# Expert tiles of a Mamba and mixture-of-experts layer: loop written out on two engines, table entries read one at a time, turns three tiles ahead

### What does this kernel compute?

```python
def _L0_ffn_ref(x, gate_w, gate_b, expert_w, expert_b):
    xt = x.reshape(-1, D_MODEL)
    logits = xt @ gate_w + gate_b
    gates = jax.nn.softmax(logits, axis=-1)
    sel = jnp.argmax(gates, axis=-1)
    onehot = jax.nn.one_hot(sel, NUM_EXPERTS, dtype=xt.dtype)
    y_all = jnp.einsum('td,edh->eth', xt, expert_w) + expert_b[:, None, :]
    out = jnp.einsum('te,eth->th', onehot, y_all)
    return out.reshape(*orig_shape[:-1], D_OUT)

xn = _layernorm(x, axis=-1)
x = x + _L0_attn_ref(xn, ...) + _L0_ffn_ref(xn, ...)      # _L0_attn_ref: the Mamba block
```

### Which lines change?

On TensorE and VectorE the loop of the last stage is written out over all 136 tiles. Each reads its table one entry at a time, eight tiles ahead of use, instead of eight entries at the start of each loop turn. TensorE turns tile t+3 ahead of the product of tile t (before: tile r+1 ahead of product r, and none across the loop's end), over four PSUM banks (`proj` and `stage`) and four `xt_t` buffers (before: two of each). SyncE, ScalarE and GpSimd keep their loops; the ring stays at eight slots.

```diff
+TURN_AHEAD = 3
-        xt_t = [free_late[:, (TILE_RING + r) * DM:(TILE_RING + r + 1) * DM] for r in range(2)]
+        xt_t = [free_late[:, (TILE_RING + r) * DM:(TILE_RING + r + 1) * DM] for r in range(4)]
         prod = yout_bank + level_bank
+        turned = proj_bank + stage_bank
...
+        def of_tile(engine, at, most):
+
+            return nc.values_load_multi_w_load_instructions(tile_i[0:1, at:at + 1], engines=[engine],
+                                                            min_val=0, max_val=most)[1][0]
...
-            def turn_tile(r):
-                ps = proj_bank[r % 2]
-                pe.transpose(ps[:, 0:P], xs_t[r][:, 0:P], ident[:, :])
-                pe.transpose(ps[:, P:2 * P], xs_t[r][:, P:2 * P], ident[:, :]).then_inc(t_turned, 1)
-
-            with pe.Fori(0, NT // TILE_RING) as i:
-                col = of_tiles(mybir.EngineType.PE, i * TILE_RING + NT, (E - 1) * KD * DM)
-                pe.wait_ge(xs_got[0], i * 16 + 16)
-                turn_tile(0)
-                for r in range(TILE_RING):
-
-                    if r < TILE_RING - 1:
-                        pe.wait_ge(xs_got[r + 1], i * 16 + 16)
-                        turn_tile(r + 1)
-                    pe.wait_ge(t_copied, i * TILE_RING + (r + 1))
-
-                    pe.wait_ge(t_sum, i * TILE_RING + (r + 1))
-                    py = prod[r % 4]
-                    for k in range(KD):
-                        ins = pe.matmul(py[:, 0:DM], xt_t[r % 2][:, k * P:(k + 1) * P],
-                                        ew_sb[:, bass.ds(col[r] + k * DM, DM)], start=(k == 0), stop=(k == KD - 1))
-                    ins.then_inc(t_product, 1)
+            def turn_tile(t):
+                pe.wait_ge(xs_got[t % TILE_RING], t // TILE_RING * 16 + 16)
+                ps, x_t = turned[t % 4], xs_t[t % TILE_RING]
+                pe.transpose(ps[:, 0:P], x_t[:, 0:P], ident[:, :])
+                pe.transpose(ps[:, P:2 * P], x_t[:, P:2 * P], ident[:, :]).then_inc(t_turned, 1)
+
+            def tile_column(t):
+                return of_tile(mybir.EngineType.PE, NT + t, (E - 1) * KD * DM)
+
+            col = [tile_column(t) for t in range(TILE_RING)]
+            pe.wait_ge(stage_copied, STAGE * NPAIR)
+            for t in range(TURN_AHEAD):
+                turn_tile(t)
+            for t in range(NT):
+                if t + TURN_AHEAD < NT:
+
+                    turn_tile(t + TURN_AHEAD)
+                pe.wait_ge(t_copied, t + 1)
+
+                pe.wait_ge(t_sum, t + 1)
+                for k in range(KD):
+                    ins = pe.matmul(prod[t % 4][:, 0:DM], xt_t[t % 4][:, k * P:(k + 1) * P],
+                                    ew_sb[:, bass.ds(col[t % TILE_RING] + k * DM, DM)], start=(k == 0), stop=(k == KD - 1))
+                ins.then_inc(t_product, 1)
+                if t + TILE_RING < NT:
+                    col[t % TILE_RING] = tile_column(t + TILE_RING)
...
-                    act.activation(xt_t[r % 2], proj_bank[r % 2][:, 0:DM], ACT.Copy).then_inc(t_copied, 1)
+                    act.activation(xt_t[r % 4], turned[r % 4][:, 0:DM], ACT.Copy).then_inc(t_copied, 1)
...
-            with dve.Fori(0, NT // TILE_RING) as i:
-                col = of_tiles(mybir.EngineType.DVE, i * TILE_RING + 2 * NT, (E - 1) * DM)
-                for r in range(TILE_RING):
-                    dve.wait_ge(xs_got[r], i * 16 + 16)
-                    dve.tensor_copy(tok_i[r], xs_t[r][:, DM:XS_W]).then_inc(t_tok, 1)
-                    dve.wait_ge(rs_got[r], i * 16 + 16)
-                    dve.wait_ge(ew_loaded, 32)
-                    dve.tensor_tensor(rs_t[r], rs_t[r], eb_sb[:, bass.ds(col[r], DM)], ALU.add).then_inc(t_biased, 1)
-                    dve.wait_ge(t_biased, i * TILE_RING + (r + 1))
-                    dve.wait_ge(t_product, i * TILE_RING + (r + 1))
-                    dve.tensor_tensor(rs_t[r], prod[r % 4][:, 0:DM], rs_t[r], ALU.add).then_inc(t_sum, 1)
+            def tile_bias(t):
+                return of_tile(mybir.EngineType.DVE, 2 * NT + t, (E - 1) * DM)
+
+            col = [tile_bias(t) for t in range(TILE_RING)]
+            dve.wait_ge(ew_loaded, 32)
+            for t in range(NT):
+                r, got = t % TILE_RING, t // TILE_RING * 16 + 16
+                dve.wait_ge(xs_got[r], got)
+                dve.tensor_copy(tok_i[r], xs_t[r][:, DM:XS_W]).then_inc(t_tok, 1)
+                dve.wait_ge(rs_got[r], got)
+                dve.tensor_tensor(rs_t[r], rs_t[r], eb_sb[:, bass.ds(col[r], DM)], ALU.add).then_inc(t_biased, 1)
+                if t + TILE_RING < NT:
+                    col[r] = tile_bias(t + TILE_RING)
+                dve.wait_ge(t_biased, t + 1)
+                dve.wait_ge(t_product, t + 1)
+                dve.tensor_tensor(rs_t[r], prod[t % 4][:, 0:DM], rs_t[r], ALU.add).then_inc(t_sum, 1)
```

### What did one profiled run look like?

One profiled execution on the slowest core, in us unless ns is written; L12 is line 12 of the kernel. 1 busy time (PEld: TensorE's weight loads), 2 busy tenths in 40 slices (PEclk: granted clock), 3 DMA queues, 4 the chain that ended last, 5 costly groups with the idle time before them and its releaser, 6 DMA issues. The chain is left out here.

```text
span 1905.6 us, 31979 instructions
## 1 busy us (share of the span) xinstructions
PE 1756.2 (92%) x9744; PEld 1392.2 (73%) x9745; DVE 1224.4 (64%) x2930; ACT 706.1 (37%) x1419; POOL 482.3 (25%) x483
## 2 busy tenths in 40 slices
PE   5799999999999999999999999999999997977877
PEld 4677777777877787778777877777777876766655
DVE  4767676666767676767666767666676757454544
ACT  3434444433444343434434344434344432122221
POOL 1111303030303030302121120303030304355565
PEclk9899999999999999999999999999999997988888
DMA  4010202020202011110102020202020102477775
GB/s 129 6 39 1 89 1 89 1 91 1 89 1 91 1 51 39 43 49 28 62 19 73 4 86 2 90 1 89 1 89 1 68 0 87 144 229 229 222 226 172
DMA packets 97503, 130.22 MB, mean 68 GB/s; under 512 B 12796, under 2 KB 83967, under 8 KB 97216
## 3 DMA queue, kind: packets, MB, share of 16 engines
q1 hardware_dynamic: 77664, 75.43, 13.2%
q0 software_dynamic: 19680, 52.79, 7.7%
HBM read 75.41 MB, written 53.81 MB: 68 GB/s over the span
## 5 line engine op out<-in xcount | busy, mean ns | idle before, releaser
L777 DVE SCALAR_TENSOR_TENSOR xc<-proj,convs,xc 128x511 f32<-128x511 f32 (+2 forms) x384 | 287.1, 748 | 178.9 <-ACT xc L626 165.8
L494 PE MATMUL yout<-gm,xct 128*128 128x512 f32 (+3 forms) x1024 | 298.5, 440 | 0.7 <-issue 0.7
L471 PEld LDWEIGHTS level<-fac 64*128 64x128 f32 x1792 | 221.1, 192 | 84.7 <-issue 82.2
L494 PEld LDWEIGHTS yout<-gm,xct 128*128 128x128 f32 x1024 | 184.8, 191 | 109.7 <-issue 63.4
L471 PE MATMUL level<-fac 64*128 64x64 f32 x1792 | 250.9, 282 | 10.4 <-DVE gm L809 10.4
L398 PE MATMUL proj<-xt_hi,win_hi 128*128 128x512 f32 x512 | 227.2, 444 | 8.4 <-DVE xc L777 7.6
L1114 POOL DMA_INDIRECT xs_dram<-xn,pos x128 | 126.6, 989 | 335.4 <-DVE pos L917 301.3
L398 PE MATMUL proj<-xt_lo,win_hi 128*128 128x512 f32 x512 | 204.5, 399 | 0.0
L398 PE MATMUL proj<-xt_hi,win_lo 128*128 128x512 f32 x512 | 203.9, 398 | 0.0
L626 ACT ACTIVATE xc<-proj,convs 128x512 f32<-128x512 f32 x128 | 99.5, 777 | 238.4 <-PE proj L398 238.4
L821 DVE SCALAR_TENSOR_TENSOR xc<-xc,convs,yout 128x512 f32<-128x512 f32 x128 | 95.5, 746 | 125.1 <-PE yout L494 125.0
(11 more groups left out here) (167 smaller groups left out, 3178.5 us busy)
## 6 DMA issues: line engine op xcount, KB each, us to landing
xn<-xs_dram SPq DMA_DIRECT2D x136, 128.5 KB, 3.0
xc<-rs_dram SPq DMA_DIRECT2D x136, 128.0 KB, 3.2
xn<-in_x SPq DMA_DIRECT2D x16, 1024.0 KB, 7.9
res<-in_x SPq DMA_DIRECT2D x16, 1024.0 KB, 5.7
out_x<-xc,pos POOLq DMA_INDIRECT x136, 3.7
xs_dram<-xn,pos POOLq DMA_INDIRECT x128, 2.6
rs_dram<-res,pos POOLq DMA_INDIRECT x128, 2.4
xc<-in_ew SPq DMA_DIRECT2D x1, 2048.0 KB, 19.0
```

Source lines behind the costliest of these rows:

```text
L471: ins = pe.matmul(ps[:, j * P // 2:(j + 1) * P // 2], kq, right, start=True, stop=True)
L494: ins = pe.matmul(ps[:, j * P:L], xct[:, j, c * P:(c + 1) * P], gm[:, ab, j * L:(j + 1) * L - j * P], start=(j == 0), stop=(j == KB - 1))
L777: ins = dve.scalar_tensor_tensor(out_c[:, s:L], proj_bank[u % 2][:, 0:L - s], convs[:, c, DC - 1 - s:DC - s], out_c[:, s:L], ALU.mult, ALU ...
```

### What were the times without the change?

| | before |
|---|---|
| median of 3 runs | 1905.05 us (1902.78 to 1910.34) |
| profiled execution, its time and its span | 1907.42 us, 1905.6 us |
| granted TensorE clock, mean over the span | 0.963 |
| PE busy over the span | 1756.2 us (92%) |
| DVE, ACT, POOL busy over the span | 1224.4 us (64%), 706.1 us (37%), 482.3 us (25%) |
| `out_x<-xc,pos` scatters (L1169), POOL | 136, 135.6 us busy, 997 ns each |
| turns (L582, L583), PE | 136 of each, mean 316 and 306 ns |
| `xc<-proj` copies (L738), ACT | 136, 50.7 us busy, 383 ns each |

### Faster or slower?

Run time went up by 2.4%.

The changed kernel took 1952.72 us (median of 4 runs, 1946.36 to 1953.84) against 1904.44 us before: ratio 1.0236, 95% interval [1.0212, 1.0261]. It is slower by about 48 us. The profiled execution took 1946.36 us, its span was 1944.4 us.

A forecast was written before the change was run, and what follows sets the result against it. The ring's round over five tiles plus SyncE's table-read gap was taken to bound the last stage: (3.8 + 3 x 9.0)/16 = 1.93 to 2.23 us. At 2.0 us a tile, 136 x 0.29 = 40 us are added: 1945 us, range 1890 to 1988.

The forecast's parts named there:

- The round through the ring: Last stage: slot reloaded only after its tile's output left; 9.0 to 10.6 us over five tiles, 1.81 to 2.12 us each.
- SyncE's table read as a second part: Last stage: SyncE still reads its table in eights, 3.8 us between two loads, counted once in 16 tiles.
- The form of the sum: Last stage: three rounds of the ring and one SyncE gap in 16 tiles, (3.8 + 3 x 9.0)/16 = 1.93 to 2.23 us.
- upper bound of 2.23 us: Last stage: top of the predicted 1.93 to 2.23 us a tile; a group's first tile had a 10.6 us round.
- The step left out: Kernel before, last stage: ring round spread over seven tiles, 1.3 to 1.5 us a tile, called just hidden.
- TensorE's 2.5 us stall: Kernel before, last stage: about 2.5 us idle per group of eight, from the loop's turn and eight table reads.
- the forecast's other side: Round shrinks to about 7.5 us, TensorE's clock stays high: 1.5 us a tile, 1876 us; faster given 0.17.
- The size: Last stage: at 2.0 us a tile, 136 x 0.29 = 40 us are added.

### Why was the prediction right?

The main cause of the loss is the order on TensorE: the turn of tile t+3 stands ahead of the product of tile t and blocks it when that tile's data is late. With this lead put back to one, and the loops still written out over the same four banks, the kernel took 1910.3 us instead of 1952.7; with a lead of two, 1927.6; with a lead of three alone in the old loops, 1962.2.

- **The round through the ring.** The prediction said that a slot is loaded again only after its tile's output has left, that this round takes 9.0 to 10.6 us, and that the new order leaves five tiles to cover it instead of seven. In the changed kernel one such round took 9.53 us for five tiles, 1.9 us a tile (some 0.9 us of it is SyncE behind with its loads), and the stage ran at 1.98 us (forecast 1.93 to 2.23, before 1.72). TensorE's wait for loads rose from 0.3 to 71.4 us. From a scatter's start to the release of its slot, the chain of the changed kernel has 2.44 to 4.64 us between 1690 and 1930 us, about 3.1 us in the middle, 0.98 us of it GpSimd's issue. The Trainium skill, "DMA: Bandwidth & Descriptors", section "Anatomy of one DMA — SWDGE (gpsimd) path", puts a fixed cost of about 2.0 us on a DMA that GpSimd issues, mostly the receipt of the write; the scatters in the middle agree with it, and what part of theirs is the receipt no run shows.
- **SyncE's table read as a second part.** SyncE loads nothing while it reads eight entries before each group of eight tiles. The prediction took this gap between two loads as 3.8 us (from start to start it is 4.14 us, 1877.56 to 1881.70) and counted it once in 16 tiles, which makes 32 us over the stage. With the read split into four, at a lead of three, the kernel took 1938.7 us, 14 us less: the gap was part of the loss. Its full price is not shown, since the split read costs SyncE more work and the clock rose with it.
- **The form of the sum, where luck helped.** The sum put three rounds and one gap into 16 tiles. The trace shows another chain: in most groups of eight one gap, and one round made longer by the two products that the longer lead puts in. In one such group the gap took 4.1 us and the rest 13.2 us, 2.17 us a tile. That 2.0 us a tile came so near the measured 1.98 is thus partly luck; the waits and the direction are not. The upper bound of 2.23 us also counts part of the gap twice: its 10.6 us are the round of a group's first tile, whose next load, at 1768.90, came only behind SyncE's read (the load before it went out at 1764.42).
- **The step left out.** The prediction called the round in the kernel before, 1.3 to 1.5 us a tile, hidden, and counted no gap in it. With a lead of one and written-out loops the gap and the round together make a chain of 12.96 us in a short group, and 1.72 us a tile on average from 1710 to 1870 us, just the pace of the old loop. So even without the longer lead the removal of TensorE's 2.5 us stall gave nothing: 1910.3 us, 0.3% above the kernel before. TensorE's idle time changed its cause, from 39 us of loop end to 47 us of waits for loads.
- **The next limit.** With a lead of one and SyncE's table read by two entries at a time, the time stayed at 1908.8 us, although the ring no longer held SyncE back (0.3 us of wait for scatters). SyncE now needed 1.63 to 1.70 us a tile by itself: four DMA issues and one read for every two tiles. Reads in eights cost it less, 7 x 1.03 + 4.12 = 11.3 us a group, 1.42 us a tile, but put their gap into the ring's chain. So the forecast's other side, 1.5 us a tile, was not reached even with a lead of one.
- **The size.** Forecast were 40 us, measured 48 between the medians, 39 between the two profiled spans. The pace of 0.26 us a tile more over 136 tiles makes 35 of these 39 us; the rest lies in stretches of the stage that were not followed.
- **The clock** does not explain the loss: the mean granted clock in the stage was 0.88 to 0.94 after and 0.85 to 0.88 before. It is part of the chain all the same: in the group told above (4.1 and 13.2 us), behind a wait of 2.70 us, products followed each other at 2.2 us; behind a wait of 0.59 us in another group it was 1.1 us.

What stays open: whether the written-out loops and the single reads would pay once SyncE's issue and table reads are off the path. No run had SyncE relieved without adding reads to it. The number of slots was eight in every run, so that only the lead in "eight minus the lead" was put to the test.

### What carries over to other kernels?

Work done ahead on an in-order engine spends ring slots: with n slots and a lead of a, the round from load over use and store to the next load has only n - a tiles to hide in. The runs bear this out for eight slots and leads of one to three (1910, 1928, 1953 us); other numbers of slots were not tried. Before lengthening a lead, add up that round from the trace and divide it by n - a. Where the engine that loads also stops between groups, add up the chain of one group too: the stop, one load, as many products as the lead, one store. More buffers between two engines help nothing when the slots that feed them are the scarce thing. And a stall worth removing should be checked against the next limits first: here TensorE's loop end (13.7 us a group) hid the ring with the gap of SyncE's table read (13.0 us in a short group, 13.8 us on average), and taking that gap apart made SyncE's own work the limit (13.0 to 13.6 us).

### What did the runs show of the hardware?

A read of table entries into registers has a part that hardly grows with the number of entries, and a part for each entry. The load itself (TENSOR_LOAD) took 0.48 us for two entries and, by kernel, 0.53 to 0.68 us for eight on SyncE, and 0.30 us for one on TensorE and VectorE (medians; single loads on SyncE took up to 0.96 us). Then each entry adds 0.25 us on SyncE, for a register operation and an assertion (FUSED_REGOPS 0.15 us, SEQ_ASSERT 0.02 us). So a read of two takes 1.2 us up to the next load's issue, and a read of eight about 2.6 us. The Trainium skill, "Runtime: NRT & Kernel Launch", section "Instruction fetch mechanics", gives about 200 ns a register for a TENSOR_LOAD, which the page describes as a load from HBM. Here the table is in SBUF, and eight entries in one load took less than 0.1 us each.

At the same work the granted clock was not the same. With a lead of one, the kernels with SyncE's reads in eights and in twos both copied 93 tiles from 1710 to 1870 us, with nearly the same matmul time, 124.3 and 124.2 us, but mean clocks of 0.88 and 0.95. In the first, TensorE waited up to 3.3 us at a time for a load; in the second the longest wait was 2.3 us. That the waits' length made the difference is not shown. In the changed kernel, turns took 0.27 us (the 2.4 GHz level) and, after an idle stretch of 2.70 us, 0.42 us (the 1.2 GHz level) for some three tiles.
